# Weighted one-hots of a counts sweep: three VectorE products merged into one, with the weights laid out in pairs and rotations

**Profile.** The page is one execution under the profiler, slowest core; times in us unless marked ns, Lnnn a source line. Parts: engine busy times, 40 slices in busy tenths (PEclk is TensorE's granted clock), DMA queues, the critical chain, the costliest instruction groups (busy, mean ns, idle before and its releaser), DMA issues. The chain is left out here.

```text
span 2213.3 us, 57018 instructions
## 1 busy us (share of the span) xinstructions
PE 1675.3 (76%) x22569; PEld 1487.5 (67%) x22569; DVE 1535.3 (69%) x2633; ACT 1239.3 (56%) x2010; POOL 940.6 (42%) x649
## 2 busy tenths in 40 slices
PE   5698999953688882278888888832699089999996
PEld 2598999952456561267777787722699068988985
DVE  6798999925476774379999999954587634444445
ACT  1355555511455551188888999831576046666665
POOL 0799999703555552088888887300000000000000
PEclk9799999975899996679999999965799589999998
DMA  1100000002111110311111101112200300000001
GB/s 54 41 13 12 12 15 13 12 7 85 41 38 41 48 43 25 67 37 39 40 39 40 36 14 36 35 51 82 67 12 13 91 20 1 3 1 3 15 1 48
DMA packets 91280, 71.56 MB, mean 32 GB/s; under 512 B 22718, under 2 KB 81361, under 8 KB 90913
## 3 DMA queue, kind: packets, MB, share of 16 engines
q1 hardware_dynamic: 87687, 65.25, 10.2%
q0 software_dynamic: 3328, 2.56, 0.6%
HBM read 48.95 MB, written 18.84 MB: 31 GB/s over the span
## 5 line engine op out<-in xcount | busy, mean ns | idle before, releaser
L2144 ACT ACTIVATE branch_mask<-branch_row,att_att 128x3126 bf16<-128x3126 f32 (+1 forms) x208 | 460.7, 2288 | 45.6 <-DMA branch_row<-dst_row 30.7
L2444 PE MATMUL sage_acc<-sage_cr,sage_hl 128*128 128x448 f32 x1750 | 380.6, 372 | 0.0
L437 POOL DMA_INDIRECT swp_slab<-records,e_rows x100 | 339.6, 3396 | 86.4 <-POOLq L118 56.2
L2221 PE MATMUL branch_acc<-branch_v,branch_mask 128*128 128x102 bf16 (+1 forms) x5000 | 299.6, 214 | 59.4 <-DVE branch_mask L2171 38.2
L2400 POOL TENSOR_TENSOR sage_xr<-sage_xr,sage_b 128x640 f32<-128x640 f32 x5 | 7.8, 1578 | 791.5 <-DMA sage_xr<-x 791.5
L2444 PEld LDWEIGHTS sage_acc<-sage_cr,sage_hl 128*128 128x128 f32 x1750 | 324.7, 190 | 27.6 <-issue 0.4
L2177 DVE TENSOR_TENSOR branch_mask<-branch_mask,k_C 128x3126 bf16<-128x3126 bf16 (+1 forms) x208 | 314.2, 1558 | 16.2 <-ACT branch_mask L2144 15.4
L2470 ACT ACTIVATE sage_cr<-k_C 128x896 fp32r<-128x896 bf16 x250 | 235.2, 945 | 160.2 <-PE sage_acc L2444 155.7
L2221 PEld LDWEIGHTS branch_acc<-branch_v,branch_mask 128*128 128x128 bf16 (+1 forms) x5000 | 256.2, 100 | 85.8 <-DVE branch_mask L2171 42.3
L2528 DVE CAST sage_cr<-k_C 128x896 fp32r<-128x896 bf16 x250 | 127.7, 511 | 229.5 <-PE sage_acc L2444 226.1
L361 PE MATMUL swp_pw<-swp_key_hot,swp_low_hot 128*128 128x100 bf16 x1568 | 201.0, 217 | 30.5 <-DVE swp_key_hot L355 30.4
(11 more groups left out here) (298 smaller groups left out, 2985.6 us busy)
## 6 DMA issues: line engine op xcount, KB each, us to landing
branch_row<-dst_row SPq DMA_DIRECT2D x24, 384.0 KB
mean_feat<-in_edge_attr SPq DMA_DIRECT2D x100, 72.0 KB, 1.9
branch_row<-dst_row SPq DMA_DIRECT2D x8, 411.0 KB
table<-lin_tab SPq DMA_DIRECT2D x5, 340.0 KB, 5.4
branch_tab<-table SPq DMA_DIRECT2D x8, 212.5 KB
att_sums<-branch_mask SPq DMA_DIRECT2D x8, 212.5 KB, 2.4
post_sums<-att_sums SPq DMA_DIRECT2D x5, 340.0 KB, 3.3
table<-lin_tab SPq DMA_DIRECT2D x5, 322.5 KB, 2.2
```

Of the source, the lines that this page charges most:

```text
L437: pool.indirect_dma_start(slab[:, t % 2, j * ROW:(j + 1) * ROW, :].rearrange("p e f -> p (e f)"), None, k.records, bass.IndirectOffsetOnAx ...
L2144: nc.scalar.activation(mask[:, slot(e, s), cols(lo, hi)], row[:, cols(lo, hi)], ACT.Relu, bias=g.att[:, 1, bass.ds(h + s * heads, 1)], sca ...
L2221: ins = pe.matmul(block_of(e, t)[0:wide.stop - wide.start], mask[:, slot(e, s), wide], v[:, s, 0:2, :, :].rearrange("p x r c -> p (x r c)" ...
L2444: ins = pe.matmul(acc[:, bank, 0:hi - lo], hl[:, part, g % RING, :], cr[:, n % CR_SLOTS, lo - first:hi - first], start=False, stop=s == TI ...
```

**Timings so far.**

| | us |
|---|---|
| median of 3 runs | 2216.1 |
| lowest and highest of them | 2214.35, 2217.44 |
| the profiled execution | 2215.09 |
| its span in the profile | 2213.3 |

**Reference program.**

```python
# L0: weighted neighbour sums
neigh = segment_sum(h[edge_src] * edge_val[:, None], edge_dst, num_segments=N_NODES)
x = (1.0 + eps) * h + neigh
x = relu(x @ W1 + b1)
x = relu(x @ W2 + b2)
# L1: the same edges without weights, divided by the degree
summed = segment_sum(x[src], dst, num_segments=N_NODES)
# L2: two attention layers over src, dst; L3: five mean layers over src, dst
```

**Modification.** The three products become one instruction. For that the weights are kept apart from the low part and the key, in pairs of windows: for each pair of windows three parts, each with two values. Because a window's first matmul takes two segments at one regular distance, the key one-hots of all three slots are kept in one place (index 0 of the new tile), and the three products of slot s behind it (index 1 + s); the first weight part must then stand at position s within its slot. So the weights are kept in three rotations, one for each slot, and TensorE turns seven fields (the weight parts 0, 1, 2, 0, 1), out of which ScalarE copies three rotations. The table semaphore is raised twice per tile.

```diff
+def merged_hots(dve, k, low_hot, hot, s, tab, weights, of, hot0, seen):
+    n = of.stop - of.start
+    low = tab[:, 0, of].rearrange("p (h c) -> p h c", c=QW).unsqueeze(2)
+    key = tab[:, 1, of].rearrange("p (h c) -> p h c", c=PAIR).unsqueeze(2)
+    shape = [P, n // PAIR, KEYS, PAIR]
+    whole = [P, n // PAIR, PARTS, KEYS, PAIR]
+    dve.tensor_tensor(hot[:, 0, :, s], k.keys.rearrange("p t a c -> p (t a) c").unsqueeze(1).broadcast_to(shape),
+                      key.broadcast_to(shape), ALU.is_equal).then_inc(hot0, 1)
+    dve.tensor_tensor(low_hot[:, :, :, :], k.lows[:, :, :].unsqueeze(1).broadcast_to([P, n // QW, P, QW]),
+                      low.broadcast_to([P, n // QW, P, QW]), ALU.is_equal)
+    dve.wait_ge(hot0, seen)
+    return dve.tensor_tensor(hot[:, 1 + s], hot[:, 0, :, s:s + 1].broadcast_to(whole),
+                             weights[:, of.start // PAIR:of.stop // PAIR].unsqueeze(3).broadcast_to(whole), ALU.mult)
+
+def merged_sums(pe, out, low_hot, hot, s, h, c, start):
+    pe.matmul(out[:, 0:2 * KEYS], low_hot, hot[:, 0:2 + s:1 + s, h, s, :, c], start=start, stop=False,
+              skip_group_check=True)
+    for part in range(1, PARTS):
+        ins = pe.matmul(out[:, KEYS:2 * KEYS], low_hot, hot[:, 1 + s, h, (s + part) % PARTS, :, c], start=False,
+                        stop=part == PARTS - 1, skip_group_check=True)
+    return ins
...
-        tab = m.sb("tab", [P, 2, 2 + PARTS, TW], BF16)
+        tab = m.sb("tab", [P, 2, 2, TW], BF16)
+        weights = m.sb("weights", [P, 2, HOTS, TW // PAIR, PARTS, PAIR], BF16)
...
-        key_hot = m.sb("key_hot", [P, HOTS, BW // PAIR, 1 + PARTS, KEYS, PAIR], BF16)
+        hot = m.sb("hot", [P, 1 + HOTS, BW // PAIR, PARTS, KEYS, PAIR], BF16)
...
-        pT = m.ps("pT", [P, 2 + PARTS, TW], BF16)
+        pT = m.ps("pT", [P, 1 + 2 * PARTS, TW], BF16)
...
-                        dve.wait_ge(tabs, t + 1)
+                        dve.wait_ge(tabs, 2 * (t + 1))
...
-                    one_hots(dve, k, low_hot[:, n % HOTS], key_hot[:, n % HOTS], tab[:, t % 2],
-                              slice(b * BW, (b + 1) * BW), hot0, n + 1).then_inc(hots, 1)
+                    merged_hots(dve, k, low_hot[:, n % HOTS], hot, n % HOTS, tab[:, t % 2], weights[:, t % 2, n % HOTS],
+                                slice(b * BW, (b + 1) * BW), hot0, n + 1).then_inc(hots, 1)
...
-                    nc.scalar.activation(tab[:, t % 2], pT[:, :, :], ACT.Copy).then_inc(tabs, 1)
+                    nc.scalar.activation(tab[:, t % 2], pT[:, 0:2, :], ACT.Copy).then_inc(tabs, 1)
+                    for s in range(HOTS):
+                        parts = pT[:, 2 + -s % PARTS:2 + -s % PARTS + PARTS, :].rearrange("p f (h c) -> p f h c", c=PAIR)
+                        ins = nc.scalar.activation(weights[:, t % 2, s].rearrange("p h f c -> p f h c"), parts, ACT.Copy)
+                    ins.then_inc(tabs, 1)
...
-                        pe.wait_ge(tabs, t)
+                        pe.wait_ge(tabs, 2 * t)
...
-                                            *(slab[:, t % 2, :, 3 + f] for f in range(PARTS)))):
+                                            *(slab[:, t % 2, :, 3 + f % PARTS] for f in range(2 * PARTS - 1)))):
...
-                            ins = window_sums(pe, pw[:, u % QUADS, c * 2 * KEYS:(c + 1) * 2 * KEYS],
-                                              low_hot[:, n % HOTS, q, :, c], key_hot[:, n % HOTS, q * (QW // PAIR) + c // PAIR, :, :, c % PAIR], c == 0)
+                            ins = merged_sums(pe, pw[:, u % QUADS, c * 2 * KEYS:(c + 1) * 2 * KEYS],
+                                              low_hot[:, n % HOTS, q, :, c], hot, n % HOTS,
+                                              q * (QW // PAIR) + c // PAIR, c % PAIR, c == 0)
```

More of the change, by code:

```diff
@@ L387, in sweep_counts @@
         evicted, contracted, v_ready = (m.sem(n) for n in ("evicted", "contracted", "v_ready"))
+        assert HOTS == PARTS
         order = [(t, b) for t in range(TILES) for b in range(batches_of(t))]
```

**Predicted.** Sweep bound by TensorE's tile loop with one VectorE batch in it, plus slab waits from standing gathers; -0.6 + 0.7 - 11 - 1.5 - 0.7 = -13.1 from 2215.1 gives 2202.0 us, range 2190 to 2217.

**Outcome.** The kernel now needs 1.1% less time.

The kernel after took 2191.99 us (median of 4 runs, 2188.51 to 2195.18), the kernel before beside it 2216.77 us (4 runs, 2214.35 to 2220.95): ratio 0.9886, 95% interval 0.9864 to 0.9908. The forecast was 2202.0 us, with 2190 to 2217 as its range. So the sign and the range held.

What follows compares the result with a forecast made beforehand.

Steps and rivals of the forecast that it cites:

- Products, batch, loop: Sweep: merging saves 0.135 us a batch; with +0.11 us of transposes, net -0.025 us a tile, -0.6 us in 24.
- The slab waits: VectorE's waits for gathered slabs in the sweep: standing gather released 0.81 us earlier, 15 waits shrink, 11 us saved.
- waits vanish: Rival: longer idle before the copy lets four gathers through every tile, saving all 19.5 us; 2193.5 us, chance 0.25.
- the 1.43 us gap: VectorE idle gap at 103.67 in the kernel before, followed by no slab wait; cited for the waits vanishing.
- the first gap lets it go: Reading: a gather stands still while VectorE runs two-input instructions back to back, until the first gap.
- The start: Sweep before its first slab wait: -1.5 us over eleven VectorE-bound batches, +0.7 us once for uncovered table copies and transposes.
- The end: Last full tile of the sweep, where TensorE waits 0.61 us for each of about five batches: -0.7 us.
- The halved rate: Rival: threefold repeated input streams at one element a cycle, merged product 1.32 us, VectorE bounds sweep; 2277 us, chance 0.03.
- Less often: Rival: fewer instruction boundaries in a batch let gathers through less often; slower, 2237 us if every tile misses, chance 0.09.
- Release follows the copy: Rival: standing gather is released by the copy, not the gap, so 0.81 us is worth nothing; about 2212 us, chance 0.18.

Runs made afterwards that it cites:

- the layout alone: Kernel after with its rotations, seven transposes and four table copies, but the product again as three instructions: 2212.18 us against 2214.41, ratio 0.9989.
- the copy later: Kernel after with the copy of the contraction's result moved behind the VectorE batch that followed it: 2187.38 us, ratio 0.9872.

**Why the prediction was right, and where its sizes were off.**

**Products, batch, loop: right.** A product of 0.771 us against the 0.77 forecast, batches 1.57 us apart as forecast, tiles without a wait 14.46 us against 14.52 - 0.025 = 14.495. Seven transposes take 0.42 us (254.71 to 255.13 on TensorE) against 0.33: +0.09, where 0.11 was taken. The four table copies take 0.81 us (255.24 to 256.05 on ScalarE), and only the first tile waits for them. The first matmul of a window, with its segments apart, has a median of 215 ns before and after.

**The slab waits: right in mechanism, too small, the term that failed.** The step said that the standing gather is freed 0.81 us earlier and that each wait shrinks by up to that. In the first tiles this is what happened: long gathers of 10 us in place of 11, idle before the copy 0.97 us, waits of about 0.6 in place of 1.4. Two things were missing.

- What a wait costs. I counted a us of wait as a us of tile, and before it nearly was: 1.26 us of wait made a tile of 15.69 (179.63 to 195.32) where 14.52 was due, 1.17 more. After, the five periods from 114.39 to 188.18 average 14.76 us with waits of 0.55 to 0.71: 0.30 over the free tile for about 0.63 us of wait, since VectorE, with 1.39 us in hand, makes up part. At 14.76 all 21 periods would have gained 324.4 - 309.9 = 14.5 us, not 11.6.
- The state does not last. One longer wait let a gather more through, POOL kept that lead, and 14 periods ran free: the rest, to 17.0 us. This is the rival "waits vanish", and the point I held against it, that today's tiles without a wait pass only three gathers, is what changed: with 1.39 us idle, four pass. That the longer pause does it was argued from the 1.43 us gap; the runs with a pause added show that a pause lets gathers through, and the gather at 217.79 above passes in the longer pause itself.

The reading of the rows behind this step was incomplete as well. It has the 1.41 us gather at 181.88 end with VectorE's pause, at 183.29. But the pause began at 183.34, and by the step's own distance of 0.78 us the gather was let go at 182.51: there VectorE ended a low one-hot, and its next instruction followed without a pause. Of the 37 gathers of 1.0 to 1.45 us in the sweep of the kernel before, 31 ended likewise, 0.76 to 0.79 us behind the end of a low one-hot. The held gather of 10 us and more is right as read; "the first gap lets it go" is not the whole rule.

**The start: the second size that failed.** Forecast -1.5 + 0.7, measured -4.25. The wait of 2.27 us at 91.68 is gone. POOL in the kernel before and then in the kernel after, the twelfth gather, which the third tile needs:

```profile
75.76 14.43 POOL L437 DMA_INDIRECT swp_slab<-records,e_rows  x1 [0.30 <-issue]
```

```profile
74.42 1.27 POOL L466 DMA_INDIRECT swp_slab<-records,e_rows  x1 [0.30 <-issue]
78.54 19.58 POOL L466 DMA_INDIRECT swp_slab<-records,e_rows  x1 [2.85 <-PE swp_pT L541]
```

Before it stood; after it passed. The next one, for the fourth tile, stood in its place, at no cost in this stretch; the key that waited 1.53 us at 103.69 is that tile's. First key to first copy took 34.9 and 35.4 us in the kernel before and the layout alone, and 31.4 to 31.5 in the three runs of the kernel before with a pause and the copy in its old place. So some 3.4 us of the 4.25 are the freed gather and the rest the shorter batches. I had taken that wait as given. Why the merged kernel lets just this gather pass was not tried by itself. The traces show where it differs: in the kernel after the gather was issued 0.41 us ahead of the second key (74.83), and it passed; in the run with the copy later, which has the same instructions up to there, it was issued 0.47 us behind that key (75.69), and it stood 13.18 us, as it did behind the second key of the kernel before (75.43):

```profile
76.16 13.18 POOL L466 DMA_INDIRECT swp_slab<-records,e_rows  x1 [0.30 <-issue]
```

So this part of the gain hangs on less than a us of timing. That the total lies at the rival's 2193.5 is in part chance too: the rival had 20.1 us from the tiles and 0.8 from the start, and 17.0 and 4.25 were measured.

**The end: right.** -0.70 us, as forecast.

**The other rivals.** The halved rate is out by the product's 771 ns. "Less often" is out: with fewer boundaries between instructions more gathers passed. "Release follows the copy" is out: after 118.91 the long gather ended at 129.01, ahead of the copy at 129.18.

The Trainium skill, "SBUF — State Buffer", section "Who interferes with whom", says that a VectorE instruction with at most one SBUF input, outside the two-port modes, does not contend with GpSimd, and that the lock is held by an instruction. Here a memset between two-input instructions freed nothing, while a wait of 0.04 us did, and gathers stood through dozens of instructions: the traces look as if the lock could outlast an instruction, which the page does not state.

**What to carry to other kernels.**

When POOL's gathers last ten times their usual while VectorE is full, look for the moment at which they end: here it is mostly 0.78 us behind the next point at which VectorE runs out of work. One wait of VectorE for its own last result, put where the gathers stand, gave as much as merging 392 instructions away, and it frees the order of the rest (with it the copy's place was worth another 368.19 - 361.82 = 6.4 us of sweep; without it, in the execution that was profiled, it cost 3.6). Before costing an edit that shortens a busy engine, ask which pauses of it others live on: the same edit can give them or take them.

**What the runs showed of the hardware that was not expected.**

- A gather can be held through many instructions of VectorE, up to 19.58 us over a dozen batches. A pause as short as 0.04 us freed it; a memset of 0.11 us did not. A pause is not always needed: with the copy later, gathers of 10.9 to 12.0 us ended 0.77 to 0.79 us behind the product ahead of the copy, which followed at once, and in the kernel before two of 9.47 us (249.32 and 310.73) ended 0.77 us behind a product inside the stream. Which ends of an instruction let a gather go stays open.
- Not every gather stands. Behind the added pause at batch 5 (166.66) those issued at 167.75 and 169.03 passed in 0.97 and 1.13 us and the one at 170.46, 3.8 us behind it, stood until the copy; with the pause at batch 3, one issued 2.9 us behind it stood (167.95). But in the kernel before, one issued 0.2 us behind a key that had waited stood too (184.80, 11.15 us, behind the key at 184.60), and at batch 1 one issued 0.9 us behind the key did. Whether the key instruction itself starts the standing, or how far VectorE's queue runs ahead, was not tried and stays open.
- A bf16 product with one input repeated threefold along a middle dimension ran at the rate of the plain one: one every 0.69 us for 1200 elements, beside one every 0.277 us for 400.
